# A normalised, gated grid convolution: W + I made by GpSimd from the scaled weights, the waits of the statistics matmul split, and a finer head

## The diff under test

GpSimd makes W + I as the sum of the scaled weights, which ScalarE made, and the identity; VectorE made it before, from the unscaled weights. Five of the eight waits of the statistics matmul move to chunk 5, three stay in front of it in chunk 6. ScalarE squares the last third of an image in one instruction, not two, and the store of third 0 goes ahead of it. In the head, the last half of image 0 is loaded, summed and squared in two quarters, VectorE's addition of the left neighbours of rows 16 to 31 is cut into four, and two fillers stand behind the statistics matmul, not one.

```diff
@@ -38,8 +38,10 @@
     TPIX = PIX // THIRDS
     TROWS = H // THIRDS
-    HALVES = 6
-    HPIX = PIX // HALVES
+    HPIX = TPIX // 2
+    QPIX = HPIX // 2
+    PIECES = 5
+    FIRST_PIECES = 7
     FIRST = 4 * W
@@ -54,13 +56,17 @@
     ROW_0, T0, T1, T2, ENDS, ROW_95, SQUARES = range(7)
     SUMS = SQUARES
-    EPS_COLUMN = SQUARES + HALVES
+    EPS_COLUMN = SQUARES + PIECES
     STATS = EPS_COLUMN + 1
-    EXTRA = 3
+    EXTRA = 4
     SECOND = -EXTRA
+    MORE = FIRST_PIECES - PIECES
 
     def extra(t):
         return EXTRA if t == 0 else 0
+
+    def more(t):
+        return MORE if t == 0 else 0
 
...
@@ -188,6 +195,8 @@
             if t == 0:
                 wait_first_half(engine, j)
+                if j == THIRDS - 1:
+                    engine.wait_ge(third_quarter_in, 16)
             engine.wait_ge(x_in[t % SLOTS][j], 16 * (t // SLOTS + 1))
...
@@ -248,7 +257,11 @@
                 at = j * TPIX
                 sp.dma_start(x_third(0, j, 0, HPIX), x_dram[0, :, at:at + HPIX]).then_inc(first_half_in[j], 16)
-                sp.dma_start(x_third(0, j, HPIX, HPIX), x_dram[0, :, at + HPIX:at + TPIX]).then_inc(x_in[0][j], 16)
+                if j < THIRDS - 1:
+                    sp.dma_start(x_third(0, j, HPIX, HPIX), x_dram[0, :, at + HPIX:at + TPIX]).then_inc(x_in[0][j], 16)
+            sp.dma_start(x_third(0, 2, HPIX, QPIX),
+                         x_dram[0, :, PIX - HPIX:PIX - QPIX]).then_inc(third_quarter_in, 16)
+            sp.dma_start(x_third(0, 2, HPIX + QPIX, QPIX), x_dram[0, :, PIX - QPIX:PIX]).then_inc(x_in[0][2], 16)
             sp.dma_start(params[:, :], params_dram).then_inc(params_in, 16)
@@ -270,16 +283,33 @@
 
             def square(t, h):
-                if t == 0 and h % 2 == 0:
-                    wait_first_half(act, h // 2)
-                else:
-                    wait_x(act, t, h // 2)
+
+                j = h // 2
+                at, n = (h % 2 * HPIX, HPIX) if j < THIRDS - 1 else (0, TPIX)
+                wait_x(act, t, j)
                 if h == 0:
                     act.wait_ge(shift_ready, t + 1)
-                if t or h:
-                    act.wait_ge(squares_done, t * HALVES + h)
-                nc.scalar.activation(junk[:, :], x_third(t, 0, h * HPIX, HPIX), ACT.Square, bias=of(shift, t),
+                act.wait_ge(squares_done, t * PIECES + MORE + h)
+                nc.scalar.activation(junk[:, 0:n], x_third(t, j, at, n), ACT.Square, bias=of(shift, t),
                                      accum_out=stat(t, SQUARES + h)).then_inc(squares_done, 1)
+
+            def square_first(n):
+
+                j = min(n // 2, THIRDS - 1)
+                at = (n * HPIX if n < FIRST_PIECES - 1 else PIX - QPIX) - j * TPIX
+                size = HPIX if n < FIRST_PIECES - 2 else QPIX
+                if n == FIRST_PIECES - 2:
+                    act.wait_ge(third_quarter_in, 16)
+                elif n % 2 and n < FIRST_PIECES - 2 or n == FIRST_PIECES - 1:
+                    wait_x(act, 0, j)
+                else:
+                    wait_first_half(act, j)
+                if n:
+                    act.wait_ge(squares_done, n)
+                else:
+                    act.wait_ge(shift_ready, 1)
+                nc.scalar.activation(junk[:, 0:size], x_third(0, j, at, size), ACT.Square, bias=of(shift, 0),
+                                     accum_out=stat(0, SQUARES + n)).then_inc(squares_done, 1)
 
@@ -359,8 +389,8 @@
             nc.scalar.preload_act_table_set("natural_log_exp_and_others")
             take_shift(0)
-            for h in range(HALVES):
-                square(0, h)
+            for n in range(FIRST_PIECES):
+                square_first(n)
             take_moments(0)
@@ -389,9 +419,8 @@
                     take(t, 3)
                     seed(t, 6)
+                    store(t, 0)
                     square(t + 1, 4)
-                    store(t, 0)
-                    square(t + 1, 5)
                     take(t, 5)
...
@@ -500,7 +530,17 @@
                 nc.gpsimd.tensor_tensor(cells, cells, edge[t % 2][:, 2 * TROWS:H, 1], ALU.add).then_inc(s_ready[2], 1)
 
-            nc.gpsimd.memset(stats[:, EXTRA + EPS_COLUMN::STATS], EPS * PIX).then_inc(eps_set, 1)
+            def add_eye(t):
+
+                pool.wait_ge(w_ready, t + 1)
+                if t == 0:
+                    pool.wait_ge(params_in, 16)
+                if t >= 2:
+                    pool.wait_ge(chunk_mixed, (t - 1) * CHUNKS)
+                nc.gpsimd.tensor_tensor(w_plus_eye[t % 2][:, :], w_scaled[t % 2][:, :], eye,
+                                        ALU.add).then_inc(w_plus_eye_ready, 1)
+
+            nc.gpsimd.memset(stats[:, EXTRA + MORE + EPS_COLUMN::STATS], EPS * PIX).then_inc(eps_set, 1)
             for t in range(-1, IMAGES):
@@ -510,6 +550,8 @@
                     fix_top(t + 1)
                     fix_bottom_right(t + 1)
+                    if t + 1 < LAST:
+                        add_eye(t + 1)
 
@@ -539,20 +581,20 @@
                                                accum_out=stat(t, T0 + j)).then_inc((first_summed, rest_summed)[j], 1)
 
-            def add_first(j, half):
+            def add_first(j, at, n, column):
 
                 if j:
                     wait_x(dve, 0, j - 1)
-                if half:
+                if at < HPIX:
+                    wait_first_half(dve, j)
+                elif j == THIRDS - 1 and at < HPIX + QPIX:
+                    dve.wait_ge(third_quarter_in, 16)
+                else:
                     wait_x(dve, 0, j)
-                else:
-                    wait_first_half(dve, j)
-                at = W if (j, half) == (0, 0) else half * HPIX
-                n = (half + 1) * HPIX - at
                 here, up, left = x_third(0, j, at, n), x_third(0, j, at - W, n), x_third(0, j, at - 1, n)
                 nc.vector.scalar_tensor_tensor(out=s_third(0, j, at, n), in0=up if j == 2 else here, scalar=1.0,
                                                in1=left if j == 2 else up, op0=ALU.mult, op1=ALU.add,
-                                               accum_out=stat(0, SECOND + j if half else T0 + j)).then_inc(
+                                               accum_out=stat(0, column)).then_inc(
                                                    rest_summed if j else first_summed, 1)
@@ -560,7 +602,7 @@
                     dve.wait_ge(first_summed, t + 2)
                 else:
-                    dve.wait_ge(rest_summed, 2 * t + 3)
+                    dve.wait_ge(rest_summed, 2 * t + 4)
                 cells = s_rows(t, j, row, n)[:, :, 1:W]
@@ -608,7 +650,8 @@
                 if t:
                     dve.wait_ge(var_ready, t)
-                nc.vector.tensor_scalar(squares_junk[:, :], ps_mean[:, extra(t) + SUMS:extra(t) + STATS], 2.0, of(offset_sq, t),
+                at, n = extra(t) + SUMS, PIECES + more(t) + 1
+                nc.vector.tensor_scalar(squares_junk[:, 0:n], ps_mean[:, at:at + n], 2.0, of(offset_sq, t),
                                         ALU.mult, ALU.add, accum_out=of(minus_var, t)).then_inc(var_ready, 1)
@@ -629,13 +672,6 @@
                 nc.vector.scalar_tensor_tensor(out=of(scale, t), in0=of(guess, t), scalar=of(newton, t), in1=of(gate, t),
                                                op0=ALU.mult, op1=ALU.mult).then_inc(gate_steps, 1)
-                if t == LAST:
-                    return
-                dve.wait_ge(gate_steps, t * 2 + 2)
-                if t >= 2:
-                    dve.wait_ge(chunk_mixed, (t - 1) * CHUNKS)
-                nc.vector.scalar_tensor_tensor(out=w_plus_eye[t % 2][:, :], in0=gcn_w, scalar=of(scale, t),
-                                               in1=eye, op0=ALU.mult, op1=ALU.add).then_inc(w_plus_eye_ready, 1)
 
@@ -649,10 +685,14 @@
 
             sum_first_row(0)
-            for j in range(THIRDS):
-                add_first(j, 0)
-                add_first(j, 1)
+            add_first(0, W, HPIX - W, T0)
+            add_first(0, HPIX, HPIX, SECOND)
+            add_first(1, 0, HPIX, T1)
+            add_first(1, HPIX, HPIX, SECOND + 1)
+            add_first(2, 0, HPIX, T2)
+            add_first(2, HPIX, QPIX, SECOND + 2)
             sum_last_row(0)
+            add_first(2, HPIX + QPIX, QPIX, SECOND + 3)
             add_left(0, 0, 1, MIDDLE // 2)
@@ -660,7 +700,8 @@
             sum_first_row(1)
             middle_top(0)
-            end_top(0)
+            for row in range(END, TROWS, END // 4):
+                add_left(0, 0, row, END // 4)
             dve.wait_ge(params_in, 16)
@@ -702,20 +743,23 @@
                                  stop=True).then_inc(shift_mixed, 1)
 
-            def mix_stats(t):
+            def wait_stats(t):
+
                 pe.wait_ge(first_summed, t + 2)
-                pe.wait_ge(rest_summed, 2 * t + 4)
-                pe.wait_ge(rows_summed, t + 3 if t else 2)
-                if 0 < t < LAST:
-                    pe.wait_ge(first_rows_summed, t)
```

(35 more changed lines are left out.)

## The program it belongs to

```python
def _gn(v, G=32, eps=1e-5):                       # v: (32, 128, 96, 96) f32
    g = v.reshape(B_, G, C_ // G, H_, W_)
    m = jnp.mean(g, axis=(2, 3, 4), keepdims=True)
    s = jnp.var(g, axis=(2, 3, 4), keepdims=True)
    return ((g - m) / jnp.sqrt(s + eps)).reshape(v.shape)

def _L0_conv_ref(x, w_fc1, w_fc2, gcn_w, gcn_b):
    y = x.mean(axis=(2, 3))
    y = sigmoid(relu(y @ w_fc1.T) @ w_fc2.T)      # one gate for each image and channel
    xg = x * y[:, :, None, None]
    # edges: upper neighbour -> pixel, left neighbour -> pixel, pixel -> itself
    deg = segment_sum(ones, dst, num_segments=n)
    dinv = rsqrt(deg)
    norm = dinv[src] * dinv[dst]
    xw = xg as (b, pixels, c) @ gcn_w
    agg = segment_sum(xw[:, src] * norm, dst)
    return (agg + gcn_b) as (b, c, h, w)

x = x + _L0_conv_ref(_gn(x), w_fc1, w_fc2, gcn_w, gcn_b)
```

## The kernel as it stood

| what | value |
|---|---|
| median of 3 executions | 724.25 us (723.55 to 724.74) |
| profiled execution: its own time, and its span | 723.64 us, 721.8 us |
| mean granted TensorE clock, share of full speed | 0.995 |
| busy, share of the span: PE, DVE, ACT, POOL | 98%, 97%, 92%, 56% |
| mean DMA traffic over the span | 420 GB/s |
| PE's share of the chain of work that ended last | 96% |
| ... of which the main matmuls, L757 and L762 | 70% and 23% |
| ... of which the small matmuls L719, L726, L731, L738 | 1% each |

### Profiler output for the unedited kernel

The page is one execution under the profiler, slowest core; times in us unless marked ns, Lnnn a source line. Parts: engine busy times, 40 slices in busy tenths (PEclk is TensorE's granted clock), DMA queues, the critical chain, the costliest instruction groups (busy, mean ns, idle before and its releaser), DMA issues.

```text
span 721.8 us, 8041 instructions
## 1 busy us (share of the span) xinstructions
PE 707.2 (98%) x1804; PEld 321.9 (45%) x1804; DVE 697.6 (97%) x781; ACT 666.3 (92%) x1084; POOL 407.3 (56%) x549
## 2 busy tenths in 40 slices
PE   6899999999999999999999999999999999999996
PEld 2444444444444444444444444444444444444442
DVE  6989999999999999999999999999999999999994
ACT  6799999999999999999999999999999999999973
POOL 1537655557655557655557655557655567655570
PEclk9899999999999999999999999999999999999999
DMA  9999999999999999999999999999999999999958
GB/s 366 428 415 430 429 429 429 429 428 429 430 429 427 430 426 430 427 429 429 428 429 429 429 429 429 427 431 427 432 425 430 428 431 426 430 428 429 421 238 338
DMA packets 28990, 302.84 MB, mean 420 GB/s; under 512 B 3216, under 2 KB 3472, under 8 KB 4880
## 3 DMA queue, kind: packets, MB, share of 16 engines
q1 hardware_dynamic: 14832, 151.79, 49.7%
q10 hardware_dynamic: 14112, 150.54, 49.1%
HBM read 151.32 MB, written 150.99 MB: 419 GB/s over the span
## 4 chain that ended last, share of the span: by engine, by line
PE 96%; DMA 1%; issue 1%; DVE 0%; SPq 0%; ACT 0%; DVEq 0%
PE ps L757 70%; PE ps L762 23%; DMA x_slots<-in_x 1%; PE ps_mean L719 1%; PE ps_gate L731 1%; PE ps_gate L726 1%; PE ps_gate L738 1%; PE ps L774 0%; DVE s_ring L565 0%; DVE x_slots L594 0%; PE ps_gate L702 0%; SPq L251 0%; SPq L250 0%; SPq L247 0%; SPq L246 0%
## 5 line engine op out<-in xcount | busy, mean ns | idle before, releaser
L757 PE MATMUL ps<-s_ring,w_scaled 128*128 128x512 f32 x1152 | 544.0, 601 | 0.0
L757 PEld LDWEIGHTS ps<-s_ring,w_scaled 128*128 128x128 f32 x1152 | 212.2, 191 | 231.7 <-issue 230.6
L281 ACT ACTIVATE junk<-x_slots,shift 128x1536 bf16<-128x1536 f32 x192 | 300.3, 1564 | 5.8 <-DMA x_slots<-in_x 2.6
L565 DVE TENSOR_TENSOR s_ring<-s_ring,x_slots 128x1520 f32<-128x1520 f32 (+4 forms) x129 | 220.2, 1708 | 0.3 <-issue 0.3
L341 ACT ACTIVATE x_slots<-ps,bias 128x1024 f32<-128x1024 f32 x190 | 209.2, 1101 | 6.1 <-PE ps L757 5.7
L538 DVE SCALAR_TENSOR_TENSOR s_ring<-x_slots 128x2976 f32<-128x2976 f32 (+1 forms) x62 | 204.6, 3301 | 0.7 <-POOL s_ring L485 0.7
L762 PE MATMUL ps<-x_slots,w_plus_eye 128*128 128x512 f32 x372 | 192.5, 599 | 0.0
L490 POOL TENSOR_TENSOR s_ring<-s_ring,edge 128x64 f32<-128x64 f32 x32 | 11.8, 369 | 228.6 <-DVE s_ring L565 228.6
L586 DVE SCALAR_TENSOR_TENSOR x_slots<-ps,bias,x_slots 128x1024 f32<-128x1024 f32 x97 | 123.9, 1277 | 1.3 <-PE ps L757 1.3
L435 POOL TENSOR_TENSOR stats<-x_slots 128x1 f32<-128x1 f32 x32 | 104.8, 3274 | 11.5 <-DMA x_slots<-in_x 11.5
L336 ACT ACTIVATE ps<-x_slots 128x1024 f32<-128x1024 f32 x97 | 99.7, 1028 | 7.1 <-DVE x_slots L586 0.9
(11 more groups left out here) (59 smaller groups left out, 359.7 us busy)
## 6 DMA issues: line engine op xcount, KB each, us to landing
out<-x_slots ACTq DMA_DIRECT2D x95, 1536.0 KB, 19.5
x_slots<-in_x SPq DMA_DIRECT2D x93, 1536.0 KB, 13.0
x_slots<-in_x SPq DMA_DIRECT2D x5, 768.0 KB, 9.3
out<-x_slots ACTq DMA_DIRECT2D x2, 512.0 KB, 4.9
x_slots<-in_x SPq DMA_DIRECT2D x1, 576.0 KB, 4.1
out<-x_slots SPq DMA_DIRECT2D x2, 256.0 KB, 4.8
params<-in_params SPq DMA_DIRECT2D x1, 256.5 KB, 12.1
x_slots<-in_x SPq DMA_DIRECT2D x1, 192.0 KB, 2.8
```

The costliest lines, as they stand in the source:

```text
L281: nc.scalar.activation(junk[:, :], x_third(t, 0, h * HPIX, HPIX), ACT.Square, bias=of(shift, t), accum_out=stat(t, SQUARES + h)).then_inc( ...
L565: nc.vector.tensor_tensor(cells, cells, x_rows(t, j * TROWS + row, n)[:, :, 0:W - 1], ALU.add).then_inc(lefts_added, 1)
L757: last = nc.tensor.matmul(bank, w_scaled[t % 2][:, :], s_third(t, j, pixel, BANK), start=how != SEEDED, stop=how != MIXED, skip_group_chec ...
```

## Timing with the edit

Change in run time: -0.18%.

| | kernel before | changed kernel |
|---|---|---|
| median of 10 executions | 723.87 us (723.20 to 724.92) | 722.40 us (721.91 to 725.08) |
| ratio, with its 95% interval | 1 | 0.9982 (0.9974 to 0.9990) |
| profiled execution, its own time and its span | 723.64 us, 721.8 us | 725.08 us, 723.3 us |
| from one statistics matmul to the next, mid-run | 21.70 us | 21.54 us until 405 us, about 22.3 us after it |

The change makes the kernel faster by 1.5 us (723.87 to 722.40), less than half of the forecast 3.4 us. The profiled execution of the changed kernel is its slowest of the ten, so its span isn't to be set against the one before; what it shows is where the time goes.

A forecast was written before the change was run, and what follows sets the result against it. TensorE was taken as the limit in the steady part, with VectorE 97% busy beside it. Gains of 2.5 + 0.4 + 0.5 = 3.4 us gave a forecast of 720.8 us, range 717.2 to 724.6.

The forecast's parts named there:

- The cap by the transfers: Whole run: stores' time to landing has grown to 26.5 us late, so transfers cap the gain at 5 to 8 us.
- The statistics matmul: Steady part: of 0.13 us TensorE loses ahead of it per image, 0.05 to 0.13 us comes back.
- W + I on GpSimd: Steady part: frees 0.35 us of VectorE an image; counts as nothing, but lets VectorE follow the faster pace.
- The term that was put at 2.5 us for 31 images: Steady part: time back at the statistics matmul, 1.6 to 4.0 us in 31 images, entered as 2.5 us.
- The strongest way to the other side: Steady part: GpSimd's W + I comes too late for the first mixed chunk; TensorE waits 0.3 us an image, about 732 us.
- The head, GpSimd's operation: Head: cutting VectorE's addition into four lets GpSimd's 2.08 us operation in between; first chunk starts about 0.4 us sooner.
- the halved last piece of image 0: Head: halving it gives VectorE nothing, since VectorE is busy with the piece before.
- The head, the clock: Head: the second filler behind the statistics matmul may keep TensorE's clock up for part of image 0; 0.5 us.

## Afterwards

### Why the prediction had the direction right and the size wrong

The main cause: the change makes the engines 7.4 us faster, and the transfers take 5.9 us of that back, so that 1.5 us are left. With every store of a third cut to half its length, so that the transfers don't bind (334 GB/s), the kernel before takes 721.37 us and the changed one 714.01 us. With the full stores it is 723.87 and 722.40 us.

Both kernels move 429 GB/s all along, which is 22.0 us for the 9.44 MB of an image; before, the engines took 21.70 us for an image, the stores' landing time grew from 15 to 26 us, and the lead that the four slots of SBUF give the loads just lasted to the end. The kernel before with W + I made by GpSimd and nothing else changed shows how near the edge that was: at the same 21.70 us, but 1.7 us ahead after image 0, it stalled from 583 us on. In the changed kernel, at 21.54 us, the lead is used up in mid-run (at 400 us in the first trace, at 470 us in the second). From there a loop of one store (26.2 us to land), one load (16.7 us) and ScalarE's first use of what was loaded takes 44.6 us for two images, 22.3 us for one. At 429 GB/s the 302.0 MB of all images take 704 us of the 722 us, whatever the engines do.

The Trainium skill, page "DMA: Bandwidth & Descriptors", section "Where 436 GB/s comes from", puts the ceiling of the fabric at 435 GB/s. The traces' 429 GB/s in both kernels agrees with a ceiling near there. The same section lets transfers between HBM and SBUF be bound by about 358 GB/s a core. Here one core moved 429 GB/s, and the measurement decides.

Point by point:

- *The cap by the transfers, forecast to allow 5 to 8 us.* This step failed, and it decided the size. The sign was read rightly, from stores that land after 26.5 us late in the run, but the 5 to 8 us were put down with no sum behind them, and the cap lay at 1.5 us. (With ScalarE's row sum later it lay at 3.2 us.) The 9.44 MB of an image at 429 GB/s need 22.0 us, more than the 21.7 us of the kernel before: it was already living on its lead. Any faster pace uses the lead up sooner and ends in a loop that is slower than the kernel before, 22.3 us against 21.70 us. So a gain in pace wins for some images and loses for the rest. The 429 GB/s and the 21.70 us stood in the trace before. That the result is not further off is in part luck: the engines' gain was forecast at 3.4 us and was 7.4 us, so two errors worked against each other.
- *Where a late load is first felt.* The forecast didn't name it. It is ScalarE's sum of the first row of the image after the next: with this one operation about 5 us later the stall is gone and the kernel takes 720.82 us, 3.2 us less than the kernel before on the same chip, where the changed kernel is 1.7 us ahead of it on another chip (722.46 us). Its engines finish 4.9 us sooner, but 2.7 us of that is lost again at the end, as the last stores land later (6.2 and not 4.8 us, the ones before them 7.4 and not 4.9 us). The rate still takes its part.
- *The statistics matmul, forecast to give back 0.05 to 0.13 us an image.* Too small: from the matmul ahead of it to the one behind it the cost fell by 0.20 us. What was missed is that the small matmul itself got shorter too, 0.14 and not 0.21 us to its successor. Whether the split of the waits or the single square does it wasn't tried apart. The trace before speaks for the waits: there the last square was complete at 301.91 us, 0.23 us before TensorE's passes ended, and TensorE still lost its 0.13 us.
- *W + I on GpSimd, forecast to count as nothing by itself but to let VectorE follow.* Right, and both halves were shown by the pace. On the kernel before, this alone left an image at 21.70 us (its 723.95 us say less, as the stall came into its last images). With all of the change but this one, an image took 21.68 us: TensorE then waits for VectorE's `pooled`, the input of the next small matmul, and the 0.20 us won at the statistics comes back 2.9 us later at the next small matmul. With both, 21.54 us. The term that was put at 2.5 us for 31 images was 0.16 x 31 = 5.0 us.
- *The strongest way to the other side, W + I too late for the first mixed chunk, about 732 us.* It did not happen. (The price doesn't come out of its terms either: 0.3 us in 31 images is 9.3 us, and 724.25 - 3.4 + 9.3 = 730.2 us.) The addition lasts 2.72 us in the trace, but ends 1.9 us before it is needed. It lasts so long since it falls beside VectorE's additions: it ends 0.3 us behind the end of VectorE's operation at 306.21 us, and VectorE's next one takes 3.57 us where it took 3.32 us with W + I on VectorE. The page "Trainium Architecture — The Big Picture" of the Trainium skill, section "What this means for kernel authors", calls this port pair "an exclusive lock (not a bandwidth split)"; the two durations agree with that.
- *The head, GpSimd's operation, forecast 0.4 us.* It came, but not by the cut that was to bring it. The operation that took 2.08 us beside VectorE takes 0.36 us, because it is over before VectorE's addition, the one cut into four, begins. What made GpSimd early is the halved last piece of image 0, which the forecast put at nothing: GpSimd's operation beside it takes 0.70 us and not 1.77 us. From the statistics matmul of image 0 to the first chunk it is 6.0 to 6.2 us in four of five traces with the new head (6.7 us in the fifth), and 6.4 to 6.8 us in three with the old one.
- *The head, the clock, forecast 0.5 us.* It came out larger where it came, but not each time. From the statistics of image 0 to those of image 1 the kernel before took 23.7 us, and 23.9 us with half-length stores, with a granted clock of 0.50 (1.2 GHz) from 22 to 28 us; with only W + I moved to GpSimd it took 23.29 us. The changed kernel with the clock at 1.00 (2.4 GHz) from 22 us on took 21.57 us, and 21.58 us with half-length stores; with 0.50 still at 24 to 26 us it took 22.60 us, and the version with the later row sum, at 0.50 from 24 to 28 us and 0.54 behind it, took 23.97 us. With W + I back on VectorE it took 22.20 us. The clock falls in all of them near a stretch in which TensorE stood idle in part (it was busy for 0.94 of the 2 us from 20 to 22 us in the kernel before). The fall came at other times with the new head, and was not removed. Whether the second filler moved it isn't shown: with the finer pieces TensorE also stands idle for 1.9 to 2.2 us ahead of the statistics matmul, where it was at most 1.1 us with the old head, and no run had the one without the other.

### What to carry to other kernels

Divide the bytes of one round by the transfer rate that the profile shows, and set it beside the pace of the engines: if the transfers need longer, the kernel lives on its buffers, and the sign of it is a landing time that grows along the run, with no wait anywhere. Then a faster engine side wins only until the lead is gone; value it by the bytes, and look for the first operation that touches a fresh buffer, as it decides when the lead ends. Where two engines are both full, price a relief of either at nothing and of both together at no more than the smaller one (here 0.16 us came of TensorE's 0.20 us). And before taking the time of a run as the worth of a change, look whether a stall late in the run covers it: the pace of the images before the stall tells more.

### What the runs showed of the hardware that was not expected

- The stall of the loop costs more than the rate asks: 22.3 us an image, where 9.44 MB at 429 GB/s is 22.0 us. Why the loop adds the 0.3 us was not settled. The profile shows 429 GB/s there as well, where 9.44 MB in 22.3 us would be 423 GB/s; that isn't explained either.
- The same load takes 13.0 us to land in the kernel before and 16.7 us in the first trace of the changed one, at the same 429 GB/s, and 13.9 us in the second trace of the same changed kernel; the stores take 26.2 and 28.9 us there. The sum of the two is 42.9 and 42.8 us. How a load and a store share the rate varied between these two traces, their sum in the loop didn't.
- A GpSimd addition of 128 elements on each partition takes 2.72 us beside VectorE's long operations, and costs VectorE 0.25 us (3.57 for 3.32 us) when it gets in between two of them. Moving W + I to GpSimd so frees VectorE of 0.10 us an image by these numbers, not of the 0.35 us that it took there.
